# VectorE's order at half-block ends: low halves, drain, then the relu sums of the next step but one

### What does this kernel compute?

```python
q = x @ Wq.T + _pe(S, D)[:, None, None, :]
...
attn_out = out.reshape(S, H, Wd, NH * depth) @ Wfc.T
o1 = _ln(x + attn_out, g1, be1)
ffn = jax.nn.relu(o1 @ W1.T + b1) @ W2.T + b2
return _ln(o1 + ffn, g2, be2)
```

### What does the change do?

At steps 7 and 15 VectorE's order goes from sums of g+2, low halves of g+1, drain to low halves of g+1, drain, sums of g+2. In the step after (0 and 8) the low halves also come before the sums, and two of four tiles of other work are put ahead of both: the output statistics at step 0, the centring of the first layer norm at step 8. That work is put ahead only from the second block on. `layer_norm1`, which nothing called, goes.

```diff
@@ -662,12 +662,8 @@
                     dve.sem_inc(dve_passed, 1)
                     dve.bn_aggr(mv[:, k, t], bn[:, k, t]).then_inc(mv_sem, 1)
 
-            def layer_norm1(n):
-                layer_norm1_centre(n)
-                layer_norm1_scale(n)
-
-            def layer_norm1_centre(n):
-                for t in range(NT):
+            def layer_norm1_centre(n, ts):
+                for t in ts:
                     dve.wait_ge(mv_ready, NT * n + t + 1)
                     dve.scalar_tensor_tensor(yz[:, t], yz[:, t], mv[:, 0, t, 0:1], g1B[:, :],
                                              ALU.subtract, ALU.mult).then_inc(zg_ready, 1)
@@ -850,7 +846,7 @@
             dve.tensor_scalar(b1S[:, :], cols[:, 0:NJ], sc[:, 2:3], None, ALU.mult).then_inc(hidden_scale, 1)
             add_attention(0, 0)
             stats(0, 0, yz, y_ready, bn_ready, mv_ready)
-            layer_norm1_centre(0)
+            layer_norm1_centre(0, range(NT))
             layer_norm1_scale(0)
             for t in range(NT):
                 dve.wait_ge(o1hi_ready, t + 1)
@@ -894,10 +890,23 @@
                     g = NJ * b + j
                     if first and j + 1 < NK:
                         low_w2(j + 1)
-                    if g + 2 < NJ * NB:
-                        hidden_combine(g + 2)
-                    if g + 1 < NJ * NB:
-                        hidden_low(g + 1)
+                    if j == 0 and not first:
+                        out_stats(b - 1, range(0, 2))
+                    if j == 8 and front and not first:
+                        layer_norm1_centre(n, (0, 1))
+                    if j not in (7, 15):
+                        if g + 2 < NJ * NB and j not in (0, 8):
+                            hidden_combine(g + 2)
+                        if g + 1 < NJ * NB:
+                            hidden_low(g + 1)
+                        if g + 2 < NJ * NB and j in (0, 8):
+                            hidden_combine(g + 2)
+                    else:
+                        if g + 1 < NJ * NB:
+                            hidden_low(g + 1)
+                        drain(b, j // NK)
+                        if g + 2 < NJ * NB:
+                            hidden_combine(g + 2)
                     if first and j in (0, 2):
                         low_w1(2 + j // 2)
                     if first and j == 0:
@@ -909,7 +918,7 @@
                     if first and j == 6:
                         residual(0, 0)
                     if not first and j == 0:
-                        out_stats(b - 1, range(NT))
+                        out_stats(b - 1, range(2, NT))
                     if front:
                         if at(0, 2):
                             if first:
@@ -929,11 +938,9 @@
                             stats(n, 0, yz, y_ready, bn_ready, mv_ready)
                         if ahead and at(6, 8):
                             x_low(b + 2, slot, range(NT))
-                    if j == 7:
-                        drain(b, 0)
                     if front:
                         if at(8, 10):
-                            layer_norm1_centre(n)
+                            layer_norm1_centre(n, range(NT) if first else (2, 3))
                         if at(9, 11):
                             layer_norm1_scale(n)
                         if at(10, 12):
@@ -951,8 +958,6 @@
                         scores_max(b + 2, None)
                     if front and j == 14:
                         residual(n, nslot)
-                    if j == 15:
-                        drain(b, 1)
 
             for b in range(NB):
                 block_steps(b, b % 2, b < NB - 1, b < NB - 2)
```

### What did one profiled run look like?

The page is one execution under the profiler, slowest core; times in us unless marked ns, Lnnn a source line. Parts: engine busy times, 40 slices in busy tenths (PEclk is TensorE's granted clock), DMA queues, the critical chain, the costliest instruction groups (busy, mean ns, idle before and its releaser), DMA issues.

```text
span 1422.1 us, 32383 instructions
## 1 busy us (share of the span) xinstructions
PE 1361.9 (96%) x13418; PEld 1199.6 (84%) x13418; DVE 1165.4 (82%) x2417; ACT 656.7 (46%) x1058; POOL 91.9 (6%) x121
## 2 busy tenths in 40 slices
PE   6869899999999999999999999999999999999996
PEld 6758788888888888888888888888888888888885
DVE  6999778797887879788787978878798887878765
ACT  6764444544444444444544444454443445434332
POOL 0740000000000000000000000000000000000000
PEclk9889999999999999999999999999999999999999
DMA  9102122120222203022220402223040320301100
GB/s 352 53 33 63 31 64 60 38 56 31 64 60 64 60 33 62 31 63 60 64 61 12 83 31 63 61 55 69 2 92 31 64 60 16 75 2 21 41 31 30
DMA packets 134562, 79.69 MB, mean 56 GB/s; under 512 B 122384, under 2 KB 124176, under 8 KB 130448
## 3 DMA queue, kind: packets, MB, share of 16 engines
q1 hardware_dynamic: 133984, 77.35, 21.6%
q10 hardware_dynamic: 432, 0.27, 0.1%
HBM read 30.42 MB, written 16.78 MB: 33 GB/s over the span
## 4 chain that ended last, share of the span: by engine, by line
PE 83%; DVE 12%; DMA 1%; issue 1%; SPq 1%; ACT 1%; POOL 0%; DVEq 0%; ACTq 0%; POOLq 0%
PE hps L1063 40%; PE macc L1082 13%; PE macc L1084 13%; PE macc L1083 13%; DVE hlo L700 3%; DVE o1b L725 2%; DVE o1b L723 2%; DVE o1b L722 2%; DVE hf L691 1%; DMA gzb<-in_w2T 1%; PE aux L1029 1%; PE aux L981 1%; PE aux L1019 1%; PE aux L1001 1%; DVE hf L692 1%
## 5 line engine op out<-in xcount | busy, mean ns | idle before, releaser
L1063 PE MATMUL hps<-oT,w1hi 128*128 128x256 f16 x4080 | 683.8, 273 | 3.7 <-DMA oT<-gzb 3.3
L1063 PE MATMUL hps<-oT,w1lo 128*128 128x256 f16 x2040 | 556.8, 273 | 0.0
L1082 PE MATMUL macc<-w,hhi 128*128 128x256 f16 x1792 | 489.4, 273 | 22.7 <-DVE o1b L725 12.4
L1084 PE MATMUL macc<-w,hlo 128*128 128x256 f16 x1792 | 489.4, 273 | 0.0
L1083 PE MATMUL macc<-w,hhi 128*128 128x256 f16 x1792 | 489.3, 273 | 0.0
L1063 PEld LDWEIGHTS hps<-oT,w1hi 128*128 128x128 f16 x4080 | 399.5, 98 | 51.3 <-DMA oT<-gzb 3.6
L424 ACT ACTIVATE hhi<-hf 128x896 f16<-128x896 f32 x256 | 242.8, 948 | 349.0 <-PE macc L1084 258.5
L413 ACT ACTIVATE hf<-hps,b1S,cc 128x256 f32<-128x256 f32 x256 | 144.5, 564 | 373.5 <-PE hps L1063 371.0
L690 DVE TENSOR_TENSOR hf<-hf 128x256 f32<-128x256 f32 x256 | 108.9, 425 | 220.0 <-ACT hf L415 219.8
L700 DVE TENSOR_TENSOR hlo<-hf,hhi 128x896 f16<-128x896 f32 x256 | 278.9, 1089 | 0.0
L1082 PEld LDWEIGHTS macc<-w,hhi 128*128 128x128 f16 x1792 | 175.2, 98 | 62.7 <-issue 28.4
(11 more groups left out here) (199 smaller groups left out, 1001.0 us busy)
## 6 DMA issues: line engine op xcount, KB each, us to landing
xb<-in_x SPq DMA_DIRECT2D x16, 1024.0 KB, 5.1
out_y<-o1b SPq DMA_DIRECT2D x15, 1024.0 KB, 3.9
w<-in_w1T SPq DMA_DIRECT2D x4, 1024.0 KB, 14.4
o1b<-in_w2T SPq DMA_DIRECT2D x2, 1024.0 KB, 15.9
peb<-in_pe_parts SPq DMA_DIRECT2D x48, 32.0 KB, 4.6
w1lo<-in_wqT SPq DMA_DIRECT2D x1, 1024.0 KB, 8.6
w1lo<-in_wfc SPq DMA_DIRECT2D x1, 1024.0 KB, 10.8
oT<-in_w2T SPq DMA_DIRECT2D x1, 1024.0 KB, 13.5
```

What stands on the lines that cost most here:

```text
L1063: mm = te.matmul(hidden_[:, q], w[:, c, cols_], oT[:, slot, o, 2 * half_:2 * half_ + 2, c], start=(k == 0), stop=(k == 3 * NC - 1))
L1082: te.matmul(out_, hhi[:, s, a], w2[:, pair, 0, m], start=(pair == 0 and i % 2 == 0), stop=False)
L1084: mm = te.matmul(out_, hlo[:, s, a], w2[:, pair, 0, m], start=False, stop=(pair == NK - 1 and i in (1, 3, 5, 6)))
```

### How fast was the old version?

| | before |
|---|---|
| median of 3 runs | 1423.07 us (1421.96 to 1424.53) |
| the profiled execution | 1423.85 us, span 1422.1 us |
| PE (matmul) busy | 1361.9 us, 96% |
| DVE (VectorE) busy | 1165.4 us, 82% |
| ACT (ScalarE) busy | 656.7 us, 46% |
| chain that ended last, shares | PE 83%, DVE 12% |
| granted TensorE clock, mean | 0.986 |

### Faster or slower?

Change in run time: -0.85%.

| | before | after |
|---|---|---|
| median | 1423.09 us (6 runs, 1420.95 to 1424.53) | 1410.63 us (6 runs, 1410.26 to 1412.9) |
| ratio | | 0.9915, 95% interval 0.9904 to 0.9926 |
| span of the profiled execution | 1422.1 us | 1409.1 us |
| granted TensorE clock, mean | 0.986 | 0.988 |

The change makes the kernel 12.5 us faster. 21.4 us were forecast.

The account below looks back on a forecast made before the run. TensorE was taken to bound the kernel, busy 96% of the span. Removing the drain loss at all 31 half ends, 31 x 0.69 = 21.4 us, gave 1401.7 us; forecast 1402 us, range 1399 to 1409.

Parts of the forecast that it names:

- one drain wait: At a half-block end TensorE waits for VectorE's drain; two steps lose 0.70 us at block end, 0.69 at mid-block.
- the later drain instructions: At the same half ends, said to cause the lost time beyond the 12.4 us of listed waits, and to gain as much.
- a full 0.69 us at each of 31 half ends: On TensorE, the loss at all 31 half ends was to go: 31 x 0.69 = 21.4 us.
- nothing is added: For the whole kernel, the claim that the change adds nothing; no size was given.
- one margin: Low halves after a block end finish near 755.7, TensorE asks at 756.6, 0.8 later at mid-block; margin near 0.9 us.
- the other side: Late sums, high and low halves miss TensorE by 1.0 us at 31 half ends: about 1432 us; slower outcome given 0.04.

### Why was the prediction right in its direction and wrong in its size?

**The main cause of the gain** is what the prediction named: VectorE's drain of the accumulators starts 1.56 us sooner at a block end (4.04 us behind the start of step 15's first product, 5.60 before), and TensorE no longer waits for it (31 waits, 12.4 us before, none after). With the new order at mid-blocks alone the kernel took 1412.8 us against 1423.0 before; with it at block ends alone 1420.6.

**The size of one drain wait was right, one reason for it was not.** The prediction took 0.69 us from the distance of the steps and not the 0.40 that the list of waits shows, and two steps at mid-block now take the 9.82 us of two plain steps. It put all of the other 0.29 down to the later drain instructions, and only 0.13 is theirs, at the seventh product, which waits for the last of them. The other 0.16 belongs to the same wait. The last matmul ahead of it started at 751.56 and the next at 752.23, 0.67 us apart where it is 0.11 in a stream, so 0.56 were lost; the list counts 0.40 of it, from the modelled end of the last matmul on:

```profile
751.56 0.27 PE L1063 MATMUL hps<-oT,w1lo 128*128 128x256 f16 x1
752.23 0.27 PE L1082 MATMUL macc<-w,hhi 128*128 128x256 f16 x1 [0.40 <-DVE o1b L725]
```

**Where the prediction failed** is its count of a full 0.69 us at each of 31 half ends, with the words that nothing is added. It rested on one margin for all that the later relu sums could delay, that of the low halves, said to be near 0.9 us. They did come in time, with 0.44 us to spare at a block end: the statistics, said to fill VectorE only until ScalarE's high halves are ready, held it for 0.5 us longer. But the same VectorE and ScalarE chain also carries the softmax split in step 1 (VectorE splits the attention weights of the next block into three bfloat16 parts), and TensorE needs it in step 2 for weighted sums of x. In the kernel before the split ended at 761.91 and TensorE began its sums at 762.18, so it had 0.27 us to spare, less than the 0.70 that TensorE was to gain; 0.10 of it is no slack, as the sums start that long after the end of the split even when TensorE stands waiting for it. Counted from step 15's first product, the split ended 17.61 us on before (761.91 - 744.30) and 17.70 after (755.79 - 738.09). It came 0.09 later, and TensorE could not pass it: of 0.70 us, 0.27 - 0.10 - 0.09 = 0.08 was left at 14 block ends. That is 14 x 0.62 = 8.7 us, and the forecast missed by 8.6 (1410.6 against 1402).

That this wait, and not another cost of the new order, took the gain, is shown by two kernels that remove it in different ways. With the split put ahead of the low halves of its step the kernel took 1404.2 us and a block 82.17 instead of 82.77 us. With the output statistics moved from step 0 to step 3 it took 1405.5 us, and a block 82.37. So the term to be corrected is 31 x 0.69: it is 16 x 0.69 + 14 x 0.08 = 12.2 us, and 0.6 us in the first block, where the waits of the kernel's start shift as well.

**Why the split did not move with the drain.** In the timelines everything behind the drain is in series: relu sums, ScalarE's high halves, relu of the next step behind them though its input was long there, low halves, the next sums, high halves, relu, the exponentials, sums, low halves, split. The drain starts 1.56 us sooner, but the first sums now stand behind its 4.3 us and not ahead of them. The two statistics tiles ahead of the low halves then hold VectorE from 747.29 until the low halves start at 748.85, while the high halves were ready at 748.35. With the statistics out of step 0 the low halves and the split came 0.4 us sooner behind the drain, and 0.40 us of a block's 0.60 came back; that part is shown. That the rest is due to the order of sums and drain is read from the timelines, and no run changes it alone.

**What the prediction named as the other side** (late low halves at every half end, about 1432 us) is real when only steps 7 and 15 get their new order and steps 0 and 8 keep the old one: 1439.8 us, with 28.3 us of TensorE's waits for the low halves instead of 7.8. At block ends the low halves ahead of the sums are enough to prevent it: with the statistics out of step 0 altogether TensorE waited for no low halves at any half end of the second and later blocks, and the low halves started 0.4 us sooner behind the drain; so the two tiles laid ahead of them cost time there, and the kernel was 5.1 us faster than the changed one. At mid-blocks the new order and the two tiles of centring were not tested apart.

The range, 1399 to 1409 us, left no room for a second consumer with 0.27 us to spare; a table of the margins of all that TensorE takes from VectorE in the three steps behind a half end would have shown it.

### What carries over to other kernels?

When a wait of the bounding engine is removed, that engine arrives sooner at everything behind it: list each thing it waits for in the next steps with its present slack, and count the gain only up to the smallest slack that does not move too. When work is put later on an in-order engine, follow it through the other in-order engine to the last consumer, not the first. Price a wait from the distance between repeated steps, not from the list of waits; and after moving one item, look at the order of the step behind it: here the order of steps 0 and 8, with the work laid ahead in them, decides between 1410.6 and 1439.8 us.

### What did the runs show of the hardware?

A short wait on TensorE costs more than its listed length: the split's wait is listed at 0.44 us (6.1 us for 14), and a block becomes 0.60 us shorter without it. The listed wait begins at the modelled end of the last matmul, 0.27 us after its start, while in a stream of 256-column matmuls the next one starts after 0.11. The difference is 0.16 us for each interruption. The Trainium skill, "TensorE: Matmul & The Clock Gate", section "Single matmul latency", gives (398 + N) / 2.4 ns for one bfloat16 matmul on the warm clock, which makes an estimate of 273 ns for N = 256. The trace lists 273 ns for the float16 matmuls here, but as their ends are modelled this is no measurement of its own; what the runs measure are the 0.11 us between starts and the 0.60 us of a block.
